# Expert weights held on chip and read at register addresses, with seven row buffers for sixteen

**Profiler page.** How to read it: one execution, slowest core, us unless ns; L and a number is a source line. 1 busy time by engine, 2 the same in 40 slices (tenths; PEclk the granted TensorE clock), 3 DMA queues, 4 the chain that set the end, 5 groups by cost and what they waited for, 6 DMA issues and landing times.

```text
span 586.8 us, 10312 instructions
## 1 busy us (share of the span) xinstructions
PE 499.4 (85%) x2735; PEld 396.2 (68%) x2735; DVE 350.4 (60%) x1166; ACT 330.9 (56%) x1020; POOL 240.6 (41%) x255
## 2 busy tenths in 40 slices
PE   1885799999989899999976479998989899898875
PEld 0465578788777678788645358887777777677631
DVE  5768477485685895795795535544544454455342
ACT  3465767787767887879866124544444444344310
POOL 1354002020025531025585755665556555564420
PEclk9897799999999999999997659999999999999799
DMA  8913952000201113002941469999999999994298
GB/s 310 384 58 105 336 159 74 2 1 0 67 7 56 56 38 72 2 0 74 341 173 64 137 187 370 369 348 329 319 302 319 315 303 310 290 313 123 92 328 267
DMA packets 71129, 108.54 MB, mean 185 GB/s; under 512 B 10187, under 2 KB 49304, under 8 KB 70561
## 3 DMA queue, kind: packets, MB, share of 16 engines
q1 hardware_dynamic: 61904, 90.93, 47.1%
q0 software_dynamic: 9168, 16.95, 7.9%
HBM read 81.31 MB, written 34.77 MB: 198 GB/s over the span
## 4 chain that ended last, share of the span: by engine, by line
PE 64%; DVE 12%; ACT 8%; issue 8%; DMA 3%; SPq 2%; another core or an unknown queue 1%; POOL 0%; DVEq 0%; POOLq 0%; ACTq 0%
PE ps L1347 15%; PE ps L1120 11%; PE ps L1367 10%; PE ps L1242 7%; PE ps L1116 2%; ACT lg L616 2%; PE ps L1118 2%; PE ps L1117 2%; PE ps L1198 2%; PE ps L1158 2%; PE ps L1165 2%; SPq L409 2%; DVE lg L875 2%; PE ps L1223 2%; DMA pairs<-pair_rows 2%
## 5 line engine op out<-in xcount | busy, mean ns | idle before, releaser
L545 POOL DMA_INDIRECT pair_rows<-eout,dest x127 | 125.6, 989 | 94.8 <-issue 46.9
L1347 PE MATMUL ps<-wts,xg 128*128 128x192 f32 x508 | 110.2, 341 | 9.7 <-issue 9.2
L1347 PEld LDWEIGHTS ps<-wts,xg 128*128 128x128 f32 x508 | 83.5, 198 | 15.1 <-issue 15.1
L1088 DVE COPY xg<-ps 128x256 f32<-128x256 f32 x127 | 53.7, 423 | 60.1 <-PE ps L1120 45.5
L743 ACT ACTIVATE sact<-ps 128x96 f32<-128x96 f32 x127 | 31.8, 251 | 97.2 <-PE ps L1347 52.5
L1367 PE MATMUL ps<-wts,aT 96*128 96x256 f32 x254 | 79.8, 397 | 0.2
L1101 DVE SCALAR_TENSOR_TENSOR aact<-sact,xrow,ps 128x96 f32<-128x96 f32 x127 | 39.7, 313 | 61.3 <-issue 35.9
L616 ACT ACTIVATE lg<-lg,mneg 128x128 f32<-128x128 f32 (+1 forms) x128 | 56.4, 442 | 23.9 <-DVE mneg L875 17.7
L559 ACT ACTIVATE eout<-ps 128x256 f32<-128x256 f32 x127 | 48.6, 383 | 31.8 <-PE ps L1367 24.4
L467 POOL DMA_INDIRECT slot_rows<-rows,pair_slot x48 | 48.1, 1002 | 35.2 <-DVE hit L940 22.1
L1242 PE MATMUL ps<-oT,wo_sb 128*128 128x256 f32 x256 | 58.3, 381 | 1.4 <-ACT oT L559 1.4
(11 more groups left out here) (195 smaller groups left out, 1049.9 us busy)
## 6 DMA issues: line engine op xcount, KB each, us to landing
wts<-in_experts_dram SPq DMA_DIRECT2D x127, 320.0 KB
xrow<-slot_rows SPq DMA_DIRECT2D x127, 130.0 KB
slot_rows<-zero SPq DMA_DIRECT2D x1, 8320.0 KB, 28.1
pairs<-pair_rows SPq DMA_DIRECT2D x16, 512.0 KB
wT<-in_wq_t_dram SPq DMA_DIRECT2D x1, 2048.0 KB, 8.7
wq_raw<-in_wq_l_dram SPq DMA_DIRECT2D x1, 2048.0 KB, 16.2
wo_sb<-in_wo_l_dram SPq DMA_DIRECT2D x1, 2048.0 KB, 13.4
bm<-bias_rows SPq DMA_DIRECT2D x4, 512.0 KB, 3.5
```

The lines of the kernel that those rows point to most:

```text
L545: nc.gpsimd.indirect_dma_start(out=pair_d, out_offset=bass.IndirectOffsetOnAxis(ap=dest[:, t:t + 1], axis=0), in_=eout[t % NOUT][:], in_of ...
L1088: V.tensor_copy(xg[s % 3][:], ps[:, s % 2, 0:C].rearrange("p (a t) -> p a t", a=CC)).then_inc(xt_copied, 1)
L1347: ins = nc.tensor.matmul(ps[:, 2 + u % 2, 0:I2], xg[u % 3][:, cc, :], wts[u % NBUF][:, cc * I2:(cc + 1) * I2], start=(cc == 0), stop=(cc = ...
```

**Starting point.**

| | us |
|---|---|
| median of three runs | 588.19 |
| lowest, highest | 585.46, 588.52 |
| profiled execution, its own time | 588.64 |
| span of the profiled execution | 586.8 |
| TensorE matmul busy | 499.4 |
| VectorE busy | 350.4 |
| ScalarE busy | 330.9 |
| GpSimd busy | 240.6 |

**Task.**

```python
# x: [1024, 256]; 64 experts, each token picks 8 of them
logits = x @ gate_weight.T
probs = softmax(logits)
routing_weights, selected_experts = top_k(probs, 8)     # normalised to sum 1
for e in range(64):
    gu = x @ gate_up_weights[e]                         # 256 -> 2 * 96
    gate, up = split(gu, 2)
    out = (silu(gate) * up) @ down_weights[e]           # 96 -> 256
    final += combine[:, e, None] * out
```

**Patch.** All 64 weight blocks get a place of their own in one tensor `wres` (160 KiB a partition) and are loaded once each: 19 when the projections are done, 14 after attention's last sum, the other 31 in step with the row loads. TensorE reads the further tiles' weights out of `wres` at an address from a register, and loads the table of those addresses into its registers eight tiles at a time. There are seven row buffers instead of sixteen. Two scratch tensors of the tile table are merged with others to make room, and the buffers of the end stage are placed anew.

```diff
-    NBUF = 16
+    NROW = 7
+    NLD = 16
+    EARLY = 19
+    MIDDLE = 33
...
-        wts = [at(f"wts{i}", [P, EW], take(EW * 4)) for i in range(NBUF)]
+        wres = at("wres", [P, NE * EW], w_off)
...
-            def load_wts(t, e):
-                if t >= NBUF:
-                    sp.wait_ge(dn_done, t - NBUF + 1)
-                sp.dma_start(wts[t % NBUF][:], experts[e].rearrange("e p n -> p (e n)")).then_inc(wts_ld[t % NBUF], 16)
+            def load_wts(e):
+                if e >= NLD:
+                    sp.wait_ge(wts_ld[e % NLD], 16 * (e // NLD))
+                sp.dma_start(wres[:, e * EW:(e + 1) * EW], experts[e]).then_inc(wts_ld[e % NLD], 16)
 
             def load_rows(t, r):
-                if t >= NBUF:
-                    sp.wait_ge(act_ready, t - NBUF + 1)
-                    sp.wait_ge(dest_ready, t - NBUF + 1)
+                if t >= NROW:
+                    sp.wait_ge(act_ready, t - NROW + 1)
+                    sp.wait_ge(dest_ready, t - NROW + 1)
...
             sp.wait_ge(proj_done, len(order))
-            for t in range(NBUF):
-                load_wts(t, slice(t, t + 1))
+            for e in range(EARLY):
+                load_wts(e)
+            sp.wait_ge(x_added, NB)
+            for e in range(EARLY, MIDDLE):
+                load_wts(e)
             for i in range(2):
                 sp.wait_ge(sent[i], sent_ahead(LAST[i]))
+            e = MIDDLE
             for s, t in enumerate(SEQ):
+                if s < TOPK:
+                    sp.wait_ge(last_sent[s], 16 * len(LAST))
                 if t < NE:
-                    if s >= NBUF:
-                        load_wts(s, slice(t, t + 1))
-                    if s < TOPK:
-                        sp.wait_ge(last_sent[s], 16 * len(LAST))
                     load_rows(s, slice(t * CAP, t * CAP + P))
                 else:
...
-                    r = first[(t - NE) % 8]
-                    load_wts(s, bass.ds(r // CAP, 1))
-                    load_rows(s, bass.ds(r, P))
+                    load_rows(s, bass.ds(first[(t - NE) % 8], P))
+                if s == TOPK - 1:
+                    sp.wait_ge(cols_ready, 1)
+                if s >= TOPK - 1 and s % 3 and e < NE:
+                    load_wts(e)
+                    e += 1
...
+            def weights(s, c, n, parts=P):
+                t = SEQ[s]
+                if t < NE:
+                    return wres[0:parts, t * EW + c:t * EW + c + n]
+                return wres[0:parts, bass.ds(first[t] // CAP * EW + c, n)]
...
+                if t == NE:
+                    pe.wait_ge(rows_ready, 1)
+                    for i in range(NLD):
+                        pe.wait_ge(wts_ld[i], 16 * (NE // NLD))
+                if t >= NE and (t - NE) % 8 == 0:
+                    n = min(8, TILES - t)
+                    _, loaded = nc.values_load_multi_w_load_instructions(
+                        t_rows[0:1, t - NE:t - NE + n], engines=[PE_ENGINE], min_val=0, max_val=NE * CAP - P,
...
-                        ins = nc.tensor.matmul(ps[:, 2 + u % 2, 0:I2], xg[u % 3][:, cc, :], wts[u % NBUF][:, cc * I2:(cc + 1) * I2],
+                        ins = nc.tensor.matmul(ps[:, 2 + u % 2, 0:I2], xg[u % 3][:, cc, :], weights(u, cc * I2, I2),
...
-                    nc.tensor.matmul(ps[:, 6 + d % 2, 0:C], aT[d % 2][0:I, :], wts[d % NBUF][0:I, CC * I2:EW],
+                    nc.tensor.matmul(ps[:, 6 + d % 2, 0:C], aT[d % 2][0:I, :], weights(d, CC * I2, C, I),
```

More of the change, by code:

```diff
@@ L14 @@
 SP_ENGINE = mybir.EngineType.SP
+PE_ENGINE = mybir.EngineType.PE
 P = 128
@@ L51, in adaln_attn_ffn @@
     NMORE = CAP // P - 1
-    NBUF = 16
+    NROW = 7
+    NLD = 16
+    EARLY = 19
+    MIDDLE = 33
+    HELD_W = 56
     NOUT = 8
@@ L186, in adaln_attn_ffn @@
         cond_b = at("cond_b", [P, NB * TD], k0)
+        w_off = 206 * KIB - NE * EW * 4
         o = cond_off
         i_off = at("i_off", [P, NMORE], take(32))
[L192 to L195, removed]
-        wts = [at(f"wts{i}", [P, EW], take(EW * 4)) for i in range(NBUF)]
-        assert o <= wo_off
-        o = wo_off
-        xrow = [at(f"xrow{i}", [P, RW], take((RW * 4 + 31) // 32 * 32)) for i in range(NBUF)]
+        t_row, t_left, t_num, t_has, t_ord = (
+            at(n, [P, NE, NMORE], take(NE * NMORE * 4)) for n in ("t_row", "t_left", "t_num", "t_has", "t_ord"))
         xg = [at(f"xg{i}", [P, CC, P], take(KIB)) for i in range(3)]
@@ L203, in adaln_attn_ffn @@
         aT = [at(f"aT{i}", [P, P], take(512)) for i in range(2)]
-        eout = [at(f"eout{i}", [P, C], take(KIB)) for i in range(NOUT)]
         t_cols = at("t_cols", [P, 2], take(32))
@@ L209, in adaln_attn_ffn @@
         dest = at("dest", [P, TILES + 1], take(512), U32)
[L210 to L213, removed]
+        assert o <= w_off
+        wres = at("wres", [P, NE * EW], w_off)
+        assert w_off + EARLY * EW * 4 <= wo_off
+        assert w_off + MIDDLE * EW * 4 <= rows_off[1]
+        eout = [at(f"eout{i}", [P, C], KIB * i) for i in range(NOUT)]
+        xrow = [at(f"xrow{i}", [P, RW], 8 * KIB + (RW * 4 + 31) // 32 * 32 * i) for i in range(NROW)]
+        x2tm = at("x2tm", [P, NTB, C], 16 * KIB)
+        assert 8 * KIB * TOPK <= HELD_W * EW * 4
+        pairs = [at(f"pairs{r}", [P, NTB, C], w_off + 8 * KIB * r) for r in range(TOPK)]
         ld_side, ld_x = [sem(f"ld_side{b}") for b in range(NB)], sem("ld_x")
@@ L259, in adaln_attn_ffn @@
         key_made = sem("key_made")
-        wts_ld = [sem(f"wts_ld{i}") for i in range(NBUF)]
-        rows_ld = [sem(f"rows_ld{i}") for i in range(NBUF)]
+        wts_ld = [sem(f"wts_ld{i}") for i in range(NLD)]
+        rows_ld = [sem(f"rows_ld{i}") for i in range(NROW)]
         xt_done, xt_copied, gu_done, silu_done, act_ready, at_done, at_copied, dn_done, out_copied, dest_ready = (
@@ L316, in adaln_attn_ffn @@
         LAST = (NTB - 2, NTB - 1)
-        pair_landing = lambda r, h: 16 * (len(range(2 * r + h, TILES, NBUF)) + 1)
+        pair_landing = 16 * (NE // NLD + 1)
         COLS_AT = 8
@@ L366, in _ @@
                     sp.dma_start(first_tile, zero[:].unsqueeze(1).to_broadcast([P, NE, RW])).then_inc(zeroed, 16)
-            def load_wts(t, e):
-                if t >= NBUF:
-                    sp.wait_ge(dn_done, t - NBUF + 1)
-                sp.dma_start(wts[t % NBUF][:], experts[e].rearrange("e p n -> p (e n)")).then_inc(wts_ld[t % NBUF], 16)
+            def load_wts(e):
+                if e >= NLD:
+                    sp.wait_ge(wts_ld[e % NLD], 16 * (e // NLD))
+                sp.dma_start(wres[:, e * EW:(e + 1) * EW], experts[e]).then_inc(wts_ld[e % NLD], 16)
             def load_rows(t, r):
-                if t >= NBUF:
-                    sp.wait_ge(act_ready, t - NBUF + 1)
-                    sp.wait_ge(dest_ready, t - NBUF + 1)
-                sp.dma_start(xrow[t % NBUF][:], slot_d[r, :]).then_inc(rows_ld[t % NBUF], 16)
+                if t >= NROW:
+                    sp.wait_ge(act_ready, t - NROW + 1)
+                    sp.wait_ge(dest_ready, t - NROW + 1)
+                sp.dma_start(xrow[t % NROW][:], slot_d[r, :]).then_inc(rows_ld[t % NROW], 16)
             sp.wait_ge(proj_done, len(order))
-            for t in range(NBUF):
-                load_wts(t, slice(t, t + 1))
+            for e in range(EARLY):
[3 more added lines that the diff above has]
+                load_wts(e)
             for i in range(2):
                 sp.wait_ge(sent[i], sent_ahead(LAST[i]))
+            e = MIDDLE
             for s, t in enumerate(SEQ):
+                if s < TOPK:
+                    sp.wait_ge(last_sent[s], 16 * len(LAST))
                 if t < NE:
-                    if s >= NBUF:
-                        load_wts(s, slice(t, t + 1))
-                    if s < TOPK:
-                        sp.wait_ge(last_sent[s], 16 * len(LAST))
                     load_rows(s, slice(t * CAP, t * CAP + P))
@@ L399, in _ @@
                             skip_runtime_bounds_check_because="each is 0 or an expert's base plus at most its row count less one tile")
-                    r = first[(t - NE) % 8]
-                    load_wts(s, bass.ds(r // CAP, 1))
-                    load_rows(s, bass.ds(r, P))
+                    load_rows(s, bass.ds(first[(t - NE) % 8], P))
[4 more added lines that the diff above has]
+                    e += 1
+            assert e == NE
             for r in range(TOPK):
@@ L524, in _ @@
             nc.gpsimd.iota(i_off[:], pattern=[[P, NMORE]], base=P, channel_multiplier=0, allow_small_or_imprecise_dtypes=True)
-            nc.gpsimd.iota(ei_row[:], pattern=[[CAP, NE], [P, NMORE]], base=0, channel_multiplier=0,
+            nc.gpsimd.iota(t_row[:], pattern=[[CAP, NE], [P, NMORE]], base=0, channel_multiplier=0,
                            allow_small_or_imprecise_dtypes=True).then_inc(consts_ready, 1)
@@ L1066, in tile_table @@
                                          initial=0.0, op0=ALU.mult, op1=ALU.add)
```

(29 more changed lines are left out.)

**After the run.** Slower: a run takes 0.59% more time than it did.

| | before | changed |
|---|---|---|
| median of 35 runs, us | 588.83 | 592.67 |
| profiled execution, its own time, us | 588.64 | 591.81 |
| span of that execution, us | 586.8 | 590.0 |

The ratio of the changed kernel to the kernel before is 1.0059, 95% interval 1.0041 to 1.0078: slower by 0.6%, 3.5 us (0.0059 x 588.8; the medians differ by 3.8).

What follows compares the result with a forecast made beforehand. The prediction took TensorE to set the pace, the DMA engines almost as full. It summed 588.2 + 13 + 4 + 1 - 3 = 603 us, shaded to 600 since the queue may hide more than half; range 579 to 623 us.

Steps and rivals of the forecast that it cites:

- the register terms: On TensorE's instruction stream: three addresses for each of 63 further tiles, half hidden, add 13 us; eight table loads add 4 us.
- The relief of the queues: On the DMA queues: 63 of 127 weight loads (20 MB of 108) fall away, credited with a 3 us gain.
- The prediction's own reading: In the expert stage: DMA engines almost full, but TensorE waits for them hardly at all; idle time put down to issue and VectorE.
- Its range for the DMA share: Around the change: the DMA engines are almost as full as TensorE, share 0.94 to 1.04.
- The early loads: At the start: 14 weight loads issued while the last rows are scattered may delay the first row tile by 1 us.
- Seven row buffers: For the row loads: seven still lead by about five tiles, 7 us, so fewer buffers cost nothing.
- The strongest way to the other side: Sequencer hides all register work, late stretches rise from 12 to 13 tiles in 20 us: about 580 us; faster, chance 0.29.

**Why the prediction had the side and missed the size.**

The prediction said 600 us, 2% slower than before; the kernel is slower, by 0.6%, 592.67 us against 588.83 (ratio 1.0059, interval 1.0041 to 1.0078). The time lies in its range of 579 to 623 us; the forecast gap of 12 us is over three times the measured one.

**The main cause** is the register work on TensorE's instruction stream: for each of the 63 further tiles three address instructions, and for every eight of them a load of the register table. With that alone added to the kernel before, all loads and buffers as they were, the ratio was 1.0061 (1.0025 to 1.0097), by its middle value the whole loss. With it taken out of the changed kernel, together with the early burst of loads and with ten row buffers instead of seven, the ratio was 0.9995 (0.9960 to 1.0031). The early burst and the buffers, undone one at a time in the changed kernel, don't do this: the 14 loads moved behind the first row loads gave 1.0075 (1.0040 to 1.0109), ten row buffers 1.0057 (1.0016 to 1.0098). Register work alone taken out gave 1.0029 (0.9995 to 1.0064), which agrees and settles nothing by itself.

**The step that failed is the size of the register terms, 13 + 4 = 17 us.** The prediction took 0.14 us for an address, from the gaps between SyncE's transfers, counted 26 us for 189 of them and let half be hidden; for the eight table loads it took half a microsecond each, all of it exposed, "since the array drains meanwhile". What the sequencer spends is 46 to 72 ns (medians) for an address and 0.60 us for a table load, 16.8 us in all. What shows in the time is 3.6 us (0.0061 x 589.9; 1.5 to 5.7 by the interval), about a fifth. SyncE's gap was no price for one instruction: in the kernel before, the address of a row load is one instruction of 43 ns (median) and a move of 29 ns, and the rest of the gap is a semaphore wait and pauses between them. The price of the instruction stood in the trace of the kernel before. And the array hides most of the sequencer's work: in the stage with register addresses neighbouring tiles still follow each other in 1.42 us, as with fixed ones, and at six of the eight table loads it doesn't drain at all, its matmuls following each other without a gap of 0.1 us. It stands still for 0.67 us at the first load and 0.65 at the last. By the Trainium skill, "Advanced Engine Details and Errata", section "Sequencer Loop", a sequencer pushes engine instructions into a queue, where they wait for their semaphores; the 1.42 us agree with array work going on while addresses are made. How much of the 3.6 us these two stops are, and how much is lost at addresses, was not tried apart and stays open.

**The relief of the queues was given 3 us of gain, and is worth nothing that can be measured.** The load of 20 MB fell away (108.54 to 87.90 MB), and the DMA share fell from 0.96 to 0.41 between 480 and 500 us. But register work under the full queues cost 1.0061, and the whole change under the light ones 1.0059. With every suspected cost undone and only the single load of each block left, the ratio was 0.9995 (0.9960 to 1.0031), so a gain of up to 2.4 us is not excluded, and the 3 us lie outside. The prediction's own reading, that TensorE waits hardly at all for those transfers, holds from 355 us on; before that TensorE waited 8.1 us for the first rows, in both kernels much alike (7.5 in the changed one). Its range for the DMA share, 0.94 to 1.04, holds from 360 to 500 us; behind that the share was 0.91 and 0.70. The 3 us were a guess beside it. Whether the slower stretches, 12 tiles in 20 us instead of 13, come in part from the traffic is open: with all suspected costs undone one profile shows the 62 steps of the further tiles in 100.0 us instead of 106.3, but that execution was 5.9 us quicker than the median of its kernel, and the timed ratio shows no such gain. One run seems to say otherwise: 320 KB copied within DRAM for each further tile took the changed kernel to 1.0190. Those copies also write 20 MB to DRAM, which the old loads did not, and they are no measure of the old loads.

**The early loads** were given 1 us. With them the first row load went out 3.9 us later, 1.7 us of it because GpSimd's scatters began later. But the first eight tiles are paced by these scatters, two for each tile and 1.27 us apart: the fifth tile was only 1.7 us late, and moving 14 of the loads away brought no time.

**Seven row buffers** were given nothing, since seven lead by about five tiles. In the changed kernel that holds: no wait for rows from 355 to 550 us, and nothing won by ten. Seven alone in the kernel before gave 1.0036 (1.0003 to 1.0068), just clear of nothing; there they may cost a microsecond or two. That stays open.

**The strongest way to the other side**, all register work hidden and the stage one tile in 20 us faster, had its first half nearly right, as about four fifths were hidden, and its second half wrong, as no gain of the 8 us behind its 580 us showed in the time.

**What to carry to other kernels.**

Bytes taken off a queue that the pacing engine doesn't wait for need not buy anything, even when the queue is full: here 20 MB less, and 0.9995 (0.9960 to 1.0031) with all side costs undone. Look at the other side of the trade, the engine that sets the pace, and ask what the saving puts into its instruction stream. Count those instructions at their own durations, which another engine's rows may show already, rather than at the gaps between its transfers, and then look how many of them the engine hides, here four fifths.

**What the runs showed of the hardware.**

In the changed kernel TensorE makes an address from a register in one fused instruction, 46 and 72 ns in the median at its two lines (46 to 100 ns in all), and loads up to eight values from on-chip memory into registers in 0.60 us (median of eight). About four fifths of this work did not show in the time. The Trainium skill, "Runtime: NRT & Kernel Launch", section "The ~15µs preamble/postamble breakdown", gives about 1.3 us for a load of registers from HBM. No run here loads them from there, and from on chip it took less than half.

In the profiles of this stage the tiles come in uneven steps: about every third one is late. VectorE's copies of the turned rows, once a tile, in the kernel before (queues at 0.98), then in the kernel with all three costs undone (queues at 0.48):

```profile
450.68 0.42 DVE L1088 COPY xg<-ps 128x256 f32<-128x256 f32 x1
452.10 0.42 DVE L1088 COPY xg<-ps 128x256 f32<-128x256 f32 x1 [0.17 <-issue]
455.25 0.43 DVE L1088 COPY xg<-ps 128x256 f32<-128x256 f32 x1 [1.90 <-PE ps L1120]
455.94 0.42 DVE L1088 COPY xg<-ps 128x256 f32<-128x256 f32 x1
```
```profile
449.33 0.41 DVE L1102 COPY xg<-ps 128x256 f32<-128x256 f32 x1
450.76 0.42 DVE L1102 COPY xg<-ps 128x256 f32<-128x256 f32 x1 [0.17 <-issue]
453.33 0.42 DVE L1102 COPY xg<-ps 128x256 f32<-128x256 f32 x1 [0.93 <-PE ps L1134]
454.02 0.41 DVE L1102 COPY xg<-ps 128x256 f32<-128x256 f32 x1
```

Three steps take 5.26 us in the first (450.68 to 455.94) and 4.69 us in the second, where three times 1.42 would be 4.26. TensorE's clock is granted in full, and the steps are there with much traffic and with little, with register work and without. Summed over the 62 further steps of the kernel before they are 18 us (106.3 less 62 x 1.42), five times what the change moved; in the kernel with all three costs undone they are 12 us (100.0 less the same 88). What makes them was not found.
